# Unread filler matmuls on TensorE in the head, the backward half and on the way to the feed-forward of a DTW and feed-forward kernel

### What does this kernel compute?

```python
def _align_one(small, large):            # small: ctx (1024, 512), large: layernorm(x)
    D = _pairwise_euclidean(small, large)
    R = _dtw_cost(D)                     # R[i,j] = D[i,j] + min(up, left, diagonal)
    i_idx, j_idx, valid = _backtrack(R, T_small, T_large)
    contrib = small[i_idx] * valid[:, None]
    return jnp.zeros((T_large, d)).at[j_idx].add(contrib)

x = x + vmap(_align_one)(ctx, layernorm(x))
h = layernorm(x)
xr = mu_r * h + (1 - mu_r) * h_prev      # h_prev: h, one token later
xk = mu_k * h + (1 - mu_k) * h_prev
x = x + sigmoid(xr @ W_r.T) * (square(relu(xk @ W_k.T)) @ W_v.T)
```

### Which lines change?

`busy(n, bank)` issues n bf16 matmuls of 128x128 with 512 columns into a PSUM bank that nobody reads; they wait for nothing and signal nothing. There are 24 of them ahead of the first transposes. In the backward half 18 stand before and 14 behind the row counts of each of four stages, and 22 behind each of the 12 unit expansions. Ahead of the feed-forward 8 stand before and 14 behind the first transposes. Their operand is the memory of `iota1`, so GpSimd writes that one earlier, ahead of `const_ready`.

```diff
+        filler = iota1[:, 0:C // 2].bitcast(BF16)
...
                                      base=0, pattern=[[-1, P]], channel_multiplier=1))
+            after(pool.iota(iota1[:, :], pattern=[[1, N]], base=1, channel_multiplier=0,
+                            allow_small_or_imprecise_dtypes=True))
             after(pool.memset(tiny[:, :], 1e-34))
...
-            after(pool.iota(iota1[:, :], pattern=[[1, N]], base=1, channel_multiplier=0,
-                            allow_small_or_imprecise_dtypes=True))
...
+            def busy(n, bank):
+                for _ in range(n):
+                    pe.matmul(ps[bank][:, :], identw[:, :], filler, start=True, stop=True)
...
             pe.wait_ge(const_ready, 1)
+            busy(24, 7)
             turn_level(0)
...
                 pe.sem_inc(ring_free, 1)
                 if k in STAGE_BLOCK:
+                    busy(18, 5)
                     row_counts(STAGE_BLOCK.index(k))
+                    busy(14, 5)
                 if k in UNIT_AT:
                     early_expand(UNIT_AT[k])
+                    busy(22, 5)
...
             expand(0)
             expand(1)
+            busy(8, 5)
             transposes(0)
+            busy(14, 5)
             for g in range(FG):
```

### Where does the old version spend its time?

The page is one execution under the profiler, slowest core; times in us unless marked ns, Lnnn a source line. Parts: engine busy times, 40 slices in busy tenths (PEclk is TensorE's granted clock), DMA queues, the critical chain, the costliest instruction groups (busy, mean ns, idle before and its releaser), DMA issues.

```text
span 1502.1 us, 20360 instructions
## 1 busy us (share of the span) xinstructions
PE 1010.0 (67%) x4152; PEld 675.2 (45%) x4152; DVE 1325.6 (88%) x9709; ACT 548.7 (37%) x830; POOL 160.3 (11%) x167
## 2 busy tenths in 40 slices
PE   4779899846633433330232677678677699999998
PEld 3663333313211112320111444445444588888887
DVE  6689999999999999999999899799796588787673
ACT  4445454334223332110111441440540255555553
POOL 4000000000000000000000000000000234343342
PEclk9889999977767666555555677676677799999999
DMA  8337554556468886472111112112112001010001
GB/s 295 48 43 137 135 134 92 114 80 127 87 155 228 224 244 134 64 218 98 32 32 33 49 49 81 58 61 72 54 45 62 5 29 57 29 56 27 17 29 43
DMA packets 195645, 134.44 MB, mean 89 GB/s; under 512 B 148768, under 2 KB 153888, under 8 KB 195520
## 3 DMA queue, kind: packets, MB, share of 16 engines
q1 hardware_dynamic: 171728, 73.61, 23.8%
q10 hardware_dynamic: 19200, 42.21, 8.4%
q0 software_dynamic: 4592, 17.32, 3.8%
HBM read 80.84 MB, written 52.28 MB: 89 GB/s over the span
## 4 chain that ended last, share of the span: by engine, by line
DVE 65%; PE 25%; ACT 4%; issue 3%; DMA 2%; SPq 0%; POOL 0%; ACTq 0%; POOLq 0%; DVEq 0%
DVE rrow L1091 18%; PE ps L969 16%; DVE reg_b L1139 10%; DVE rrow L1087 10%; DVE reg_b L1143 9%; DVE reg_b L1095 4%; DVE reg_b L1099 4%; DVE mrow L1084 4%; DVE reg_a L1122 3%; PE ps L929 2%; PE ps L951 2%; PE ps L917 1%; PE ps L802 1%; PE ps L828 1%; PE ps L961 1%
## 5 line engine op out<-in xcount | busy, mean ns | idle before, releaser
L1139 DVE TENSOR_TENSOR_SCAN reg_b<-reg_b 128x33 fp8e4<-128x33 bf16 x1120 | 324.5, 290 | 1.8
L1091 DVE TENSOR_TENSOR_SCAN rrow<-mrow,rrow,reg_b 128x33 f32<-128x33 f32 x1120 | 320.0, 286 | 0.0
L839 PE MATMUL ps<-reg_a,reg_b 128*128 128x512 f32 x448 | 212.2, 617 | 16.4 <-ACT reg_b L594 15.6
L1084 DVE TENSOR_TENSOR mrow<-rrow 128x32 f32<-128x32 f32 x1120 | 215.8, 193 | 0.6
L929 PE MATMUL ps<-reg_b,identb 128*128 128x128 f16 (+1 forms) x576 | 129.8, 399 | 123.1 <-ACT reg_b L701 77.7
L917 PE MATMUL ps<-slot 128*128 128x512 f32 x384 | 141.1, 539 | 70.7 <-DVE reg_a L1122 45.8
L1143 DVE STREAM_SHUFFLE reg_b<-reg_b 128x1 bf16<-128x1 bf16 x1120 | 169.4, 151 | 0.1
L1087 DVE STREAM_SHUFFLE rrow<-rrow 128x1 f32<-128x1 f32 x1120 | 169.1, 151 | 0.2 <-issue 0.2
L929 PEld LDWEIGHTS ps<-reg_b,identb 128*128 128x128 f16 x576 | 67.8, 121 | 182.0 <-issue 54.3
L917 PEld LDWEIGHTS ps<-slot 128*128 128x128 f32 x384 | 99.0, 272 | 112.3 <-DVE reg_a L1122 61.8
L839 PEld LDWEIGHTS ps<-reg_a,reg_b 128*128 128x128 f32 x448 | 82.8, 195 | 111.6 <-issue 95.9
(11 more groups left out here) (153 smaller groups left out, 2074.3 us busy)
## 6 DMA issues: line engine op xcount, KB each, us to landing
reg_b<-in_ctx SPq DMA_DIRECT2D x16, 1024.0 KB, 8.8
d_scratch<-reg_b ACTq DMA_DIRECT2D x64, 256.0 KB, 4.5
part_scratch<-halves ACTq DMA_DIRECT2D x32, 512.0 KB, 5.6
slot<-part_scratch POOLq DMA_DIRECT2D x16, 1024.0 KB, 5.8
reg_b<-d_scratch SPq DMA_DIRECT2D x56, 256.0 KB, 7.6
choice_scratch<-reg_b ACTq DMA_DIRECT2D x16, 528.0 KB, 5.4
reg_b<-choice_scratch SPq DMA_DIRECT2D x16, 528.0 KB, 3.5
reg_a<-in_x SPq DMA_DIRECT2D x8, 1024.0 KB, 14.8
```

Of the source, the lines that this page charges most:

```text
L839: pe.matmul(ps[q % 4][:, :], ctxT[n % 2][:, k, P * b:P * b + P], xnT[:, k, N * b + C * h:N * b + C * h + C], start=(k == 0), stop=False)
L1084: dve.tensor_tensor(mrow[:, r, 0:W], rrow[:, (r - 1) % RR, 1:W + 1], rrow[:, (r - 1) % RR, 0:W], ALU.min).then_inc(dve_step, 1)
L1091: dve.tensor_tensor_scan(rrow[:, r, 1:W + 2], mrow[:, r, :], dring[:, k % 2, t % TB, :], rrow[:, r, 0:1], ALU.min, ALU.add).then_inc(dve_s ...
L1139: dve.tensor_tensor_scan(ring_out[:, (t - 1) % RING, 1:W + 2], choice[:, t % RING, :], ring[:, t % RING, 1:W + 2], ring[:, t % RING, 0:1], ...
```

### What were the times without the change?

| | before |
|---|---|
| median of three runs | 1507.14 us |
| the profiled execution's own time | 1504.2 us |
| its span | 1502.1 us |
| TensorE busy (matmul) | 1010.0 us, 67% |
| VectorE busy | 1325.6 us, 88% |
| ScalarE busy | 548.7 us, 37% |
| GpSimd busy | 160.3 us, 11% |
| chain that ended last | VectorE 65%, TensorE 25%, ScalarE 4%, issue 3%, DMA 2% |

### What happened to the run time?

Run time stayed within half a per cent, up by 0.39%.

The changed kernel takes 1512.01 us (median of five runs, 1510.26 to 1513.83) against 1507.14 us: a ratio of 1.0039, with a 95% interval of 1.0027 to 1.0051. It is 0.4% slower. Its profiled execution took 1510.26 us, with a span of 1508.2 us, 6.1 us more than the span before.

The account below looks back on a forecast made before the run. VectorE's steps were taken to bound the forward and backward halves. Head -1.5, first stage -2.3, middle stages +2 and +2, last +2.5 summed to +2.7, with an allowance about +2 us: 1509 us, range 1502 to 1517.

Parts of the forecast that it names:

- VectorE's steps bound the kernel: Forward and backward halves: VectorE bounds them, so the change acts only where it waits: head, four stages, entering the feed-forward.
- the 22 fillers ahead of a stage's counts: Between the expansion's tail and the counts, where TensorE had no gap: 0.23 us each, about 5 us on the path.
- the counts don't shorten with the clock: At a stage: the counts take the same 7.2 to 7.4 us at a granted clock of 0.50 and of 0.87.
- the row counts would save 1.8 us at a stage: At a stage: the row counts, about 3.6 us at a clock of 0.50, may halve, saving 1.8 us.
- the first tile would save about 1 us: End of a stage's chain: the first tile, 2.09 us, saves about 1 us at a higher clock.
- the 18 fillers ahead of the row counts take 4.2 us: Before the row counts: 4.2 us at full clock, fitting into the 5.9 us in which TensorE idles for the DMA.
- The first stage was forecast to gain 2.3 us: First of four stages: no unit ahead of it, so it gains about 2.3 us.
- the head would save 1.5 us: In the head: the first 32 transposes, 7.03 us, may save 1.5 us.
- the two middle stages lose 2 us each and the last 2.5: Later stages: each middle one loses about 2 us, the last about 2.5, since shorter expansions return some of the 5.
- The allowance for quicker tails: Ends of the expansions: some allowance for their being quicker, taking the sum from +2.7 to about +2 us.
- a clock that is full through every stage: Rival, all stages: expansion's tail, row counts and first tiles shrink, returning more than the gap costs: 1501 us; faster 0.25.

### Why was the prediction right?

The changed kernel is 0.39% slower because 22 filler matmuls, 4.7 us of TensorE, stand in program order between the end of an expansion and the counts that a stage waits for, at three of the four stages. (At a stage the counts of the path go to HBM and come back, TensorE makes row counts of them, ScalarE builds matrices from those, and VectorE waits for the first tile that TensorE expands with them. At the last stage VectorE builds the matrices itself and waits for the row counts. The tail is the end of the expansion that precedes the counts.) Taking away just these three of the twelve groups brought the kernel from 0.39% slower than before to 0.72% faster (a ratio of 0.9928, interval 0.9910 to 0.9946). Taking away the other nine instead left it at 0.55% slower, not separable from the change as it was. That mechanism was forecast; several of its terms were mis-sized.

- *That VectorE's steps bound the kernel, so that only its waits for TensorE can change.* Held: VectorE's busy time rose by 0.6 us, and its waits at the four stages were 6.4, 8.3, 9.3 and 14.3 us before and 5.2, 12.4, 11.6 and 18.2 us after.
- *That the 22 fillers ahead of a stage's counts cost about 5 us on the path.* Held: 4.70 us in the chain, 0.213 us for one with 512 columns at the full clock. The Trainium skill, page "TensorE: Matmul & The Clock Gate", section "Wait — 56ns, not 53.3ns?", gives 215.7 ns from one start to the next for 512 columns at 2.4 GHz; the trace agrees to about 1%.
- *That the counts don't shorten with the clock.* Held: 7.27 us at a granted clock of 0.83, 7.43 us at 0.50.
- *That the row counts would save 1.8 us at a stage.* Nearly: a pair took 0.22 us instead of 0.43, and the row counts of the first three stages saved 1.9, 1.6 and 1.6 us, the shorter ones of the last stage 0.8. Without the fillers around them the kernel lost another 0.38%, a part of it in the late expansions.
- *That the first tile would save about 1 us.* Failed at two stages of three: it took 2.09 us as before at the first and the second stage, and 1.42 us at the third. The 14 fillers last 3 us and ScalarE builds its matrices for 7; in the 4 us without work the clock fell back to half at the second stage, while at the third it lasted into the tile.
- *That the 18 fillers ahead of the row counts take 4.2 us and hide behind the DMA.* Too short: at the first stage they took 6 us, at a mean granted clock of 0.64 (it was 0.50 through the 7.4 us of counts ahead of them), and so outlasted the DMA by about 0.7 us. The first stage was forecast to gain 2.3 us (the row counts and the first tile as forecast make 2.8; what takes the rest isn't said). It gained 1.2: 1.9 by the row counts less these 0.7, and nothing by the first tile.
- *That the head would save 1.5 us.* Not confirmed: the last normalisation of the head started 0.7 us earlier in the one trace, and the first stage's counts 0.3 us earlier. In the traces of the four kernels with other fillers taken away, whose head is the same, that normalisation starts at 77.9 to 84.1 us, against 81.8 us before. The first 32 transposes did gain: the next ones start at 24.71 us instead of 26.83. By the end of the head little of that is left.
- *That the two middle stages lose 2 us each and the last 2.5.* The second lost 4.1, of which about 1 us was a slower DMA of the counts (2.76 us instead of 1.77) and 1 us the first tile that saved nothing; the third lost 2.3. The last lost 2.4 and the way into the feed-forward returned 1.2, so 1.2 together, where 2.5 was forecast for both.

By the trace the sum is +6.1 us, and by the medians +4.9, where the terms gave +2.7, cut to +2 for quicker tails of the expansions. The head and the first stage came out 2.3 us worse than their terms, the second stage 2.1 and the third 0.3 worse, and the last stage with what follows 1.3 us better. That the time came within 3 us of the 1509 forecast is in part luck, since these errors offset each other. The first tile and the first stage were each taken as if a raised clock stayed raised until it is needed, or were there from the first filler on. The allowance for quicker tails held at the last stage alone, whose tail ended 1.5 us sooner. The tails ahead of the second and third stages ended as before, 83.5 us behind the preceding stage's first addition: there the last tile of the expansion, 1.19 us, starts behind one of VectorE's additions, which free the banks. What was named as the way to a gain, a clock that is full through every stage, did not come about.

### What carries over to other kernels?

An engine that works in program order pays for filler wherever the next real work is already due; the wait that ended last at that point, not the engine's busy share, tells which gap is idle. Here the same filler gained time in a gap that a DMA held open, since the row counts behind it ran at twice their pace. In slack it cost nothing that the times show. Behind a tail that ran straight into the critical work it cost its full length, 4.7 us each time, and taking it away there turned a loss of 0.4% into a gain of 0.7%. Look also whether the work after the filler shortens with the clock, whether the clock lasts until then, and whether the filler still fits its gap when it starts at the lower clock: 18 matmuls that were to take 4.2 us at the full clock took 6.

### What did the runs show of the hardware?

- 32 matmuls with 128 columns each, whose moving operand is read with a step of 34 two-byte elements, took 7.27 us (227 ns each) at a granted clock of 0.83 and 7.43 us at 0.50. The Trainium skill, in the section named above, gives 55.6 and 106.7 ns from start to start for 128 columns at the two levels; this case's matmuls, each with a weight load of its own, follow neither.
- These counts also didn't keep the clock. At the second stage of the changed kernel it was granted 1.00 in the 4.7 us of fillers ahead of them, 0.83 on average through 7.3 us of counts that the profile shows as 7.27 us busy, and 0.50 in the fillers behind them. At the first stage it was 0.50 all through 7.4 us of counts.
- The same gap did not always cost the clock. Behind the same 14 fillers TensorE had no work for about 4 us at the second and at the third stage of one execution: the granted clock was 0.80 in the gap and 0.50 in the tile behind it at the second (2.09 us), 1.00 and 0.81 at the third (1.42 us). What made the difference no run here shows.
